# A post-norm transformer layer on one core: the attention rewritten as one written-out schedule, with its stacks copied from SBUF to SBUF by GpSimd

### What is the reference?

```python
x = layernorm(x + attention(x))          # x: (16, 256, 128); 16 heads of 8; k and v through a latent of 32
    # q = x @ Wq + bq;  latent = x @ Wl + bl;  k = latent @ Wk + bk;  v = latent @ Wv + bv
    # softmax(q k^T * 8**-0.5) v, heads joined, @ Wo + bo
x = layernorm(x + moe(x))                # 8 experts, each takes the 1024 tokens with its highest gate
    # S = sigmoid(xt @ Wg).T;  G, I = top_k(S, 1024)
    # out = (gelu(xt[I] @ W1 + b1) @ W2 + b2) * G, added back to its tokens
```

### What was edited?

Attention is one list of steps for all engines, written out for all 256 heads, with no loop. At step s TensorE runs first pass s and second pass s - 12; the jobs have fixed steps. Stacks are ordered by term (rows 0 to 31, 32 to 63, 64 to 95) with heads as lanes of 8 rows: `k_pad` holds, for each of four lanes, a copy with zeros in the other lanes, and rows 96 to 99 hold -1 on the lane's own row (`signs`), which only the second pass reads; `q_stack` holds the shifts there. So `k_second` and its copy go, and `shift_t` is a plain ACT copy. The stacks of pairs 1 to 7 are 15 transfers from SBUF to SBUF that POOL issues (`stack_q`, `stack_k`) after it has rounded (a new CAST, L497) and cut q and k; pair 0's come in halves from SP and ACT. SP issues the shifts, x and the weights. x goes straight into `rows`. Wl @ Wk and Wl @ Wv are multiplied at the start, so `latent` goes. The copy of centred rows into `xc_all` goes: they are written back into `rows`. In the expert stage some buffers take the place of others (`hT_flat`, `v_flat`); its instructions stay.

```diff
-PREP_AT = {0: "latent", 4: "q", 2: "k", 12: "v"}
-TURN_AT = {12: "xT"}
-MAX_AT = {1: "max3", 8: "max0", 11: "max1", 13: "max2"}
-TAIL_AT = {5: "norm", 7: "oT", 9: "y", 14: "xcT", 15: "logits"}
...
+K_TERMS, Q_TERMS = ("hi", "lo", "hi"), ("hi", "hi", "lo")
+BANK = {"max": 0, "xT": 0, "q": 0, "k": 0, "v": 0, "bo": 1, "norm": 1, "oT": 1, "y": 1, "xcT": 1, "logits": 1}
+PREP_STEP = {"xT": 3, "q": 7, "k": 11, "v": 15}
+TAIL_STEP = {"norm": 32, "oT": 34, "y": 36, "xcT": 42, "logits": 44}
...
-        q_split = nc.dram_tensor("q_split", [PAIRS, NR, TERMS, DH, NG, 2, SEQ], F32, kind="Internal").ap()
-        k_split = nc.dram_tensor("k_split", [PAIRS, NR, TERMS, DH, NG, 2, SEQ], F32, kind="Internal").ap()
...
-                    for t in hi_terms:
-                        sp.dma_start(dram[pair, :, t].rearrange("r d g s i -> r (d g s i)"),
-                                     hi[:].bitcast(F32)).then_inc(stored, 16)
-                    sp.wait_ge(cut, pair + 1)
-                    sp.dma_start(dram[pair, :, 3 - sum(hi_terms)].rearrange("r d g s i -> r (d g s i)"),
-                                 lo_[:].bitcast(F32)).then_inc(stored, 16)
...
-            def half(h):
-                if h.prep:
-                    store_split(h.n + 1, h.uses)
-                load_shift("max3", h.uses, h.side)
-                if h.ahead:
-                    if h.prep:
-                        sp.wait_ge(k_stored, STORES * (h.n + 2))
-                    sp.wait_ge(first_full, 16 * (h.b + 1))
-                    sp.wait_ge(k_kept, h.b + 1)
-                    load_k(h.n + 1, h.side)
...
-                if h.prep:
-                    sp.wait_ge(q_stored, STORES * (h.n + 2))
-                for r in range(NR):
-                    if h.ahead:
-                        sp.wait_ge(second_full, 16 * h.b + 4 * r + 4)
-                        load_q(h.n + 1, h.side, r)
-                    if r < 3 and h.nxt:
-                        load_shift(f"max{r}", h.uses, h.after)
...
+            def first_half(side, q_sem, k_sems):
+                cols = slice(side * SEQ, (side + 1) * SEQ)
+                sp.wait_ge(first_q_hi, side + 1)
+                for term in (0, 1):
+                    sp.dma_start(q_stack[q_rows(term), 0, :, cols].bitcast(F32), q_hi[:, cols].bitcast(F32)
+                                 ).then_inc(q_sem, 16)
+                sp.wait_ge(first_q_cut, side + 1)
+                sp.dma_start(q_stack[q_rows(2), 0, :, cols].bitcast(F32), q_lo[:, cols].bitcast(F32)).then_inc(q_sem, 16)
...
+                sp.wait_ge(keys_zeroed[0], 4)
+                for c in range(LANES):
+                    lane = slice(32 * c, 32 * c + 32)
+                    if c == 0:
+                        sp.wait_ge(first_k_cut, side + 1)
+                    sp.dma_start(k_pad[k_rows(1, c), 0, c, :, cols].bitcast(F32), k_lo[lane, cols].bitcast(F32)
+                                 ).then_inc(k_sems[c], 16)
...
+            def load_shift(b, t):
+                copied_out(sp, ("max", 4 * b + t))
+                sp.dma_start(q_stack[ROWS_1:ROWS_2, b // 2 % 2, t, b % 2 * SEQ:(b % 2 + 1) * SEQ].bitcast(F32),
+                             shift_t[:, t].bitcast(F32)).then_inc(shift_in[t], 16)
...
+            for b in range(BATCHES):
+                pair, side = divmod(b, 2)
+                for t in range(T_GROUPS):
+                    load_shift(b, t)
+                    if side == 0 and t == 0 and pair + 2 < PAIRS:
+                        load_x(pair + 2)
+                    if b == 1 and t == 1:
+                        sp.wait_ge(keys_zeroed[1], 4)
+                        load_signs(1)
...
-            g.memset(q_stack[:].bitcast(F32), 0.0).then_inc(consts_set, 1)
-            g.memset(k_first[:].bitcast(F32), 0.0).then_inc(consts_set, 1)
-            g.memset(v_ones[:], 0.0).then_inc(hi_done, 1)
...
-                for job, full, hi, lo_, done in (("k", k_full, k_hi, k_lo, k_cut), ("q", q_full, q_hi, q_lo, q_cut)):
-                    copied_out(pool, job, uses_of)
-                    passed(pool, pool_waits)
-                    g.tensor_tensor(lo_[:], full, hi[:].bitcast(F32), ALU.subtract).then_inc(done, 1)
...
+            for c in (2, 3):
+                for t in range(T_GROUPS):
+                    ins = g.memset(k_pad[:, 0, c, t].bitcast(F32), 0.0)
+                ins.then_inc(keys_zeroed[0], 1)
+            for c in range(LANES):
+                for t in range(T_GROUPS):
+                    ins = g.memset(k_pad[:, 1, c, t].bitcast(F32), 0.0)
+                ins.then_inc(keys_zeroed[1], 1)
+            for i in range(2):
+                for side in range(2):
+                    for j in range(2):
+                        ins = g.memset(v_ones[:, i, side, j], 0.0)
...
+                copied_out(pool, (job, pair))
+                if pair > 1:
+                    pool.wait_ge(stack_in[(pair - 1) % 2], stacked_before(pair - 1))
+                else:
+                    pool.wait_ge(after_in, 16 * STACKED)
+                passed(pool, pool_waits)
+                g.tensor_copy(hi[:], full).then_inc(rounded, 1)
+                pool.wait_ge(rounded, pair)
+                g.tensor_tensor(lo_[:], full, hi[:].bitcast(F32), ALU.subtract).then_inc(cut, 1)
...
+                if pair > 1:
+                    pool.wait_ge(second_full, 32 * (pair - 1))
+                pool.wait_ge(q_cut, pair)
+                passed(pool, pool_waits)
+                for term, kind in enumerate(Q_TERMS):
+                    g.dma_start(q_stack[q_rows(term), pair % 2].bitcast(F32),
+                                (q_hi if kind == "hi" else q_lo)[:].bitcast(F32)).then_inc(stack_in[pair % 2], 16)
...
+                pool.wait_ge(k_cut, pair)
+                passed(pool, pool_waits)
+                for c in range(LANES):
+                    for term, kind in enumerate(K_TERMS):
+                        g.dma_start(k_pad[k_rows(term, c), pair % 2, c].bitcast(F32),
+                                    (k_hi if kind == "hi" else k_lo)[32 * c:32 * c + 32].bitcast(F32)
+                                    ).then_inc(stack_in[pair % 2], 16)
...
+            for pair in range(1, PAIRS):
+                add_bo(pair)
+                split(pair, "q", q_full, q_hi, q_lo, q_rounded, q_cut)
+                split(pair, "k", k_full, k_hi, k_lo, k_rounded, k_cut)
+                stack_q(pair)
+                stack_k(pair)
+                copy_v(pair)
...
-                    ins = v.tensor_scalar(shift_t[:, r], bank[0:2 * NG, 0:P], -1.0, None, ALU.mult)
...
+                    ins = s.copy(shift_t[:, t], bank[0:2 * LANES, 0:P])
...
+                if h in (0, 32):
+                    pe.wait_ge(signs_in[n], 16 * LANES)
+                if h > 1:
+                    pe.wait_ge(exp_done, h - 1)
...
+            for step in range(LAST_STEP + 1):
+                for job in JOBS_AT.get(step, ()):
+                    run_job(job)
+                if step < STEPS:
+                    first_pass(step)
+                if 0 <= step - LAG < STEPS:
+                    second_pass(step - LAG)
+                if step >= PV_STEP and (step - PV_STEP) % 4 == 0 and (step - PV_STEP) // 4 < 4 * BATCHES:
+                    pv((step - PV_STEP) // 4)
...
+            permute(wkv[:, 0], wk_nat[:])
```

More of the change, by code:

```diff
@@ L105 @@
-BASE_FIRST = uses(PROLOGUE)
-BASE_MIDDLE = [b + n for b, n in zip(BASE_FIRST, N_FIRST)]
-BASE_LAST_BUT_ONE = [b + (PAIRS - 3) * n for b, n in zip(BASE_MIDDLE, N_MIDDLE)]
-BASE_LAST = [b + n for b, n in zip(BASE_LAST_BUT_ONE, N_LAST_BUT_ONE)]
-BASE_END = [b + n for b, n in zip(BASE_LAST, N_LAST)]
-def numbers(jobs, base):
-    base, out = list(base), {}
-    for job in jobs:
-        out[job] = base[BANK[job]]
-        base[BANK[job]] = base[BANK[job]] + 1
-    return out
-def bank_1_uses_after_xT(jobs):
-    jobs = list(jobs)
-    return sum(BANK[j] == 1 for j in jobs[jobs.index("xT") + 1:])
@@ L126 @@
[L126 to L148 removed]
+LAG = 12
@@ new lines, in schedule, with numbers @@
+def schedule():
+    at = {}
+    for b in range(BATCHES):
+        for t in range(T_GROUPS):
+            at.setdefault(16 * b + 4 * t + 5, []).append(("max", 4 * b + t))
+        for job, step in TAIL_STEP.items():
+            at.setdefault(16 * b + step, []).append((job, b))
+    for n in range(1, PAIRS):
+        for job, step in PREP_STEP.items():
+            at.setdefault(32 * (n - 1) + step, []).append((job, n))
+    return at
+def numbers(at):
+    number, used = {}, [0, 0]
+    for job in [("v", 0), ("bo", 0)] + [job for step in sorted(at) for job in at[step]]:
+        bank = BANK[job[0]]
+        number[job] = used[bank]
+        used[bank] += 1
+    return number
@@ L151, with due @@
+JOBS_AT = schedule()
+NUMBER = numbers(JOBS_AT)
+def due(step, offset):
+    b, rest = divmod(step - offset, HEADS)
+    return b if rest == 0 and 0 <= b < BATCHES else None
 class Count:
```

961 lines of the change are left out of this document (464 added, 497 removed).

### Where does the old version spend its time?

One profiled execution on the slowest core, in us unless ns is written; L12 is line 12 of the kernel. 1 busy time (PEld: TensorE's weight loads), 2 busy tenths in 40 slices (PEclk: granted clock), 3 DMA queues, 4 the chain that ended last, 5 costly groups with the idle time before them and its releaser, 6 DMA issues. The chain is left out here.

```text
span 716.2 us, 11487 instructions
## 1 busy us (share of the span) xinstructions
PE 463.8 (65%) x3477; PEld 354.1 (49%) x3477; DVE 352.1 (49%) x1039; ACT 294.2 (41%) x549; POOL 230.6 (32%) x249
## 2 busy tenths in 40 slices
PE   2248594895968959869499830174888687759000
PEld 1035373663756647557377520143777476648000
DVE  5046374673854738637468348793233323322006
ACT  1106274572754736627456654050433223213005
POOL 7701011020020200201100000155588778777750
PEclk9659798897986979969779955555899878979555
DMA  6143313213122131221310005302144344333354
GB/s 175 65 127 104 109 42 114 63 44 115 50 88 82 33 120 56 68 90 42 109 52 19 2 1 164 93 16 48 36 70 71 76 74 69 49 56 33 30 94 166
DMA packets 53559, 52.21 MB, mean 73 GB/s; under 512 B 5299, under 2 KB 43158, under 8 KB 53526
## 3 DMA queue, kind: packets, MB, share of 16 engines
q1 hardware_dynamic: 41222, 41.04, 18.4%
q0 software_dynamic: 11264, 8.66, 9.3%
q10 hardware_dynamic: 1040, 2.10, 1.0%
HBM read 28.32 MB, written 23.20 MB: 72 GB/s over the span
## 5 line engine op out<-in xcount | busy, mean ns | idle before, releaser
L701 ACT ACTIVATE probs<-banks 128x512 f32<-128x512 f32 x256 | 147.9, 599 | 144.2 <-PE banks L905 141.8
L1092 DVE TENSOR_REDUCE row_max<-banks 128x2 f32<-128x512 f32 x256 | 170.0, 681 | 70.9 <-PE banks L859 69.0
L905 PE MATMUL banks<-q_stack,k_second 128*128 128x256 f32 x512 | 112.7, 305 | 66.2 <-DMA q_stack<-shift_t 63.3
L859 PE MATMUL banks<-k_first,q_stack 128*128 128x256 f32 x512 | 130.2, 342 | 0.7 <-DVE row_max L1092 0.7
L905 PEld LDWEIGHTS banks<-q_stack,k_second 128*128 128x128 f32 x512 | 85.8, 207 | 71.4 <-issue 45.9
L615 POOL DMA_INDIRECT summed<-v_ones,to_index x64 | 100.4, 1568 | 28.7 <-issue 20.5
L859 PEld LDWEIGHTS banks<-k_first,q_stack 128*128 128x128 f32 x512 | 86.4, 210 | 26.5 <-DVE row_max L1092 15.4
L755 ACT ACTIVATE hT<-banks,b_cols 128x512 f32<-128x512 f32 x64 | 42.3, 687 | 110.7 <-PE banks L1027 89.0
L1042 PE MATMUL banks<-w_buf,hT 128*128 128x128 f32 x512 | 69.2, 294 | 10.6 <-ACT hT L755 9.2
L1042 PEld LDWEIGHTS banks<-w_buf,hT 128*128 128x128 f32 x512 | 67.1, 209 | 14.2 <-issue 6.1
L601 POOL DMA_INDIRECT taken<-x_table,from_index x64 | 64.3, 1005 | 29.0 <-issue 23.9
(11 more groups left out here) (197 smaller groups left out, 671.0 us busy)
## 6 DMA issues: line engine op xcount, KB each, us to landing
k_first<-k_split SPq DMA_DIRECT2D x64, 96.0 KB
q_stack<-q_split SPq DMA_DIRECT2D x64, 96.0 KB
k_split<-k_hi SPq DMA_DIRECT2D x16, 256.0 KB
q_split<-q_hi SPq DMA_DIRECT2D x16, 256.0 KB
w_buf<-in_L_ffn_W SPq DMA_DIRECT2D x16, 256.0 KB
x_table<-rows SPq DMA_DIRECT2D x1, 2176.0 KB, 15.5
x_pair<-in_L_attn_x SPq DMA_DIRECT2D x8, 256.0 KB, 5.9
k_split<-k_lo SPq DMA_DIRECT2D x8, 256.0 KB
```

The source lines that it names most:

```text
L701: s.activation(probs[:, 4 * (r % 2) + gg], ps_second[:, k % 2], ACT.Exp, scale=SCALE).then_inc(exp_done, 1)
L859: mm = t_.matmul(o, q_stack[:, side, r, gg, i * P:(i + 1) * P], k_first[:, side, gg], start=True, stop=True)
L905: mm = t_.matmul(ps_second[:, k % 2, j * SEQ:(j + 1) * SEQ], k_second[:, h.side, gg, j * P:(j + 1) * P], q_stack[:, h.side, r, gg], start= ...
L1092: v.tensor_reduce(row_max[:, r, 2 * gg:2 * gg + 2], ps_first[:, FIRST_BANK[k]].rearrange("p (i j) -> p i j", i=2), AX, ALU.max).then_inc(f ...
```

### How long did it take before?

| | us |
|---|---|
| median of 3 runs (lowest, highest) | 707.22 (706.48, 711.65) |
| profiled execution, first to last instruction | 716.2 |
| first instruction to the first second pass (L905) | 57.4 |
| first second pass to the last batch's logits | 363.8 |
| rest: routing, experts, last norm | 295.0 |

### What was expected?

It took TensorE's stops for shifts queued behind SP's stores to bound the attention, and TensorE between stops. 716.2 - 118 (attention sooner) + 3 (late pairs) = 601 us span, 592 as a median; range 570 to 632.

### What happened to the run time?

New time over old: 0.9136, so faster.

The changed kernel takes 646.44 us (median of 4 runs, 645.38 to 648.07), the kernel before 707.41 in the same session: a ratio of 0.9136, 95% interval 0.9084 to 0.9187. So it is faster by 61 us where I had forecast 115, and the time lies outside my range of 570 to 632.

The account below looks back on a forecast made before the run.

Parts of the forecast that it names:

- The old bound: Attention: the shift's 4 KB waits behind six stores in SP's queue, stopping TensorE up to 11.0 us, 63.3 in all.
- The sum: Attention: 42 + 244 x 0.98 = 281, then 11 and 10.7 us; it ends at 303 instead of 421.2, 118 sooner.
- The bandwidth is no matter: Stack transfers of a pair: 1.5 MB at 183 GB/s take under 9 us, spread over 14 of issuing.
- rival 5: Attention: shifts still late because POOL's large transfers fill the same 16 engines; 4 us a pair, 620; 0.16 with another rival.
- GpSimd's transfers: POOL's stack issues: 1.25 us for q, 0.9 for k, 14.6 a pair, landing 2.5 later; 3 us added over seven pairs.
- Rival 4: Attention: POOL transfers so dear that the kernel is slower, above 2.2 us each; 0.06 from 640 up, 0.02 at 714 or more.
- Rival 1: First pass 0 of each pair waits on a POOL stack transfer, stops of 3 to 6 us, say 618; chance 0.24.
- The step: Attention, per head: mean 0.94, -0.03 without `latent`, +0.07 waiting for maxima, makes 0.98 us; ends 0.93 and 1.05.
- Rival 3: Attention: DVE becomes the bound at 1.05 to 1.10 us a step, 609 to 621; chance 0.16 together with another rival.
- Rival 2: DVE not held at the start (-10) or a step costs 0.93 (-12): 570 to 582, say 578; chance 0.16.
- The start: Before attention: POOL's memsets hold DVE's copies until about 16 us, then SP's issues; first second pass at about 42.
- The rest: Routing and experts behind the attention: the same instructions, so 295 us stay; dropping POOL's copy of centred rows changes nothing.

Follow-up runs that it names:

- run 11: Kernel before, with SyncE issuing the fourth group's shift ahead of the six stores instead of behind them; 695.9 us, ratio 0.9794.
- run 3: Changed kernel without the stack transfers of pairs 1 to 7, both passes reading pair 0's keys and queries; 606.5 us, ratio 0.8573.
- run 5: Changed kernel without stacks for pairs 1 to 7, plus SBUF-to-SBUF test transfers of several forms on SyncE's queue; its time says nothing, tests being part of it.
- run 7: Changed kernel without stacks, but GpSimd issues 15 same-sized transfers per pair into unused memory, each piece in its own partition; 606.2 us, ratio 0.8542.
- run 1: Changed kernel with the stack transfers of pairs 1 to 7 issued by SyncE, spread between its shifts, instead of GpSimd; 637.0 us, ratio 0.9011.
- run 8: Changed kernel without stacks for pairs 1 to 7, with DVE's maxima taken over half of the columns; 598.0 us, ratio 0.8423.
- run 4: Changed kernel with GpSimd waiting for DVE's five permutations before its 24 long memsets; 636.3 us, ratio 0.9017.
- run 9: Changed kernel with GpSimd's stacks spaced: q's transfers and three groups of k's each wait for a shift's copy; 612.1 us, ratio 0.8618.

### Why was the prediction right and wrong?

**The old bound and the direction: right, with a correction.** The stops behind SyncE's stores were the bound. But "the shift waited behind stores that have nothing to do with it" was half of it: run 11 puts the shift ahead of them for 14 us, and the reload of q stops TensorE instead. The shift's place in the queue is worth 14 of the 61 us by itself. The rest comes with the new schedule, above all, as I read it, because the way through DRAM is gone; no run takes that part alone.

**The sum, in spans.** I had the attention's end at 303, 3 us for late pairs, 295 behind it and 9 off for the median. It came at 360.27, with 285.3 behind it and 0.9 to the median. The 54 us between are these.

| term | forecast | measured | difference |
|---|---|---|---|
| first second pass | 42 | 47.0 | +5 |
| rest of the attention without stacks | 261 | 274.6 (ends at 321.57, run 3) | +14 |
| what the stacks add | 3 | 38.7 (360.27 - 321.57) | +36 |
| behind the attention, and to the median | 286 | 286.2 | 0 |

**The step that failed is "The bandwidth is no matter: 1.5 MB at the 183 GB/s of the earlier trace rows are under 9 us, spread over the 14 of issuing".** It took the speed of a window in which stores to DRAM and the reads back from it (issued from 302.42 us on) ran together, at a share of 0.52, for transfers within SBUF of another form. These went at 156, 105 and 92 GB/s in the three windows from 128 to 140 us, 118 in the mean, at a share above 1. Run 5 has 132 for q and 66 for k on the hardware queue. With GpSimd's issues of 0.55 to 0.59 us (I had 0.9 to 1.25) the backlog reached a megabyte. The argument against my rival 5, "POOL issues slowly, so no long queue builds up", fell with it, on both sides: the issues are quick, and the queue builds up anyway. That rival named the mechanism, that a shift is late because GpSimd's transfers fill the same engines, and its price of 4 us a pair is what the stops measured (29.0 in seven). That the price fits is partly luck: it was made of half of a pair's eight shifts late by 1 us, and what came was one shift late by 4.1. Its 620 lacks what the stacks cost beside the stops (38.7 - 29.0 = 9.7 us in all), the step and the start. I put the 9.7 down to the half clock that followed each stop (0.50 at 141 us; a mean of 0.93 from 60 to 345 us, against 1.00 without stacks from 60 to 310); no run isolates it. I gave it too small a chance, by an argument on GpSimd where the row needed was one on the transfers.

**GpSimd's transfers.** Issue: a median of 0.59 us for q's first two, 0.55 for the third and for k, so the number of pieces hardly matters and even my lower end of 0.6 was a little high. Rival 4, the first mechanism at a higher price, is out with it. Landing, for which I had 2.5 us from no row: 4.2 to 7.9 for q, 9.8 for k; in a form that keeps the partition it is 2.4 (run 7). The stacks themselves came in time, by luck of two errors of opposite sign. Rival 1 (the first pass waits) did not happen here and did in run 1. No starving of GpSimd's issues by DVE shows: the k issues stay between 547 and 606 ns.

**The step.** 1.04 where I had 0.98. I put +0.07 for waits on DVE; run 8 gives 0.04. TensorE's own work is 1.00 and not 0.91. The error is the base: I averaged 24 heads in 24 us and 18 in 16 of the earlier trace rows, and 18 in 16 is a short window with half a head of play at each end. In the changed kernel a stretch without preparation has 21 heads in 20 us, one with it 17 in 18:

```profile
318.00:338.00 20.00, 11.63 (x21) 1.00 0.01 2
150.00:168.00 18.00, 9.02 (x17) 1.00 0.13 32
```

Rival 3 (DVE the bound) is out by run 8: DVE's waits are worth 9 to 11 us, and my sum had 17 (244 x 0.07) for them. Rival 2's quicker step of 0.93 is out as well.

**The start.** That DVE would be held by all of GpSimd's memsets was right, and run 4 is its proof. The rows, to be read beside the earlier trace rows:

```profile
5.40 11.70 DVE L1079 COPY bias_perm<-bias_rows 1x64 f32<-1x64 f32 x4
...
12.76 3.75 POOL L453 MEMSET v_flat<- 128x512 f32 x8
...
23.95 7.60 ACTq L635 DMA_DIRECT2D k_pad<-k_hi  x8
...
31.60 0.47 ACT L626 ACTIVATE q_hi<-banks,bias_cols 128x256 fp32r<-128x256 f32 x1 [7.67 <-issue]
...
32.10 3.63 SPq L347 DMA_DIRECT2D q_stack<-q_hi  x2
```

Of the 5 us too few, 3.6 are ACT's. It issues eight transfers (7.60 us) before it rounds the second half, so SyncE's last 15 issues begin at 32.1 and not at 28.5. I had costed SyncE's issues and forgotten ACT's. The other 1.4 are the 15 issues themselves, which took until 45.16, 13.1 us and not 11.7. The rule of the Trainium skill (SBUF — State Buffer, Who interferes with whom) that I weighed, that DVE and GpSimd exclude each other for an instruction, would let DVE in at a border. Then the second pass would have begun at 31 to 33; but DVE got in at none of the borders from 5.4 to 16.5.

**The rest.** 295 us behind the attention were the profiled run's, with a hold in it: DVE waited 8.4 us (490.8 to 499.2) for nothing that the trace names. Run 11 has the same code there and takes 286.0. My subtracting 9 for the median met this by its sum.

### What carries over to other kernels?

Price a transfer by a row of its own form: here the same bytes in another form took three times the engines' time, on either queue. A small urgent transfer can be late behind what was issued before it on another queue of the core, so count the megabytes that stand issued and not landed at its moment, and space the large ones around it: a few waits on GpSimd were worth 34 us here. And when the first of several waits at one bottleneck is taken away, look for who stands next in the same line before counting its length as gain.

### What did the runs show of the hardware?

- Transfers within SBUF on the hardware queue (run 5): 365 GB/s from 128 partitions to the same 128; 132 for several in a row from 128 into 32 partitions, one alone 394 for 0.4 us and then 80; 180 for two from 32 partitions into 32 others in pieces of 8 KB; 66 for transfers of 64 KB into 8 partitions, at half of the engines.
- On the software queue q's and k's transfers together went at 156, 105 and 92 GB/s at full engines, and spaced (run 9) k's at 84.
- A transfer of 4 KB on the hardware queue moved no packet for 6.5 us while the software queue had 1.1 MB issued ahead of it, at a DMA share of 1.07 (changed kernel).
- An issue of a direct transfer takes GpSimd 0.55 us for 64 KB and 0.55 to 0.59 for 256 KB; SyncE took 0.67 and about 0.6 for the same (run 1).
- DVE's small copies in SBUF were held from 5.4 to 16.6 us across the borders of GpSimd's memsets (changed kernel); with 24 memsets behind the copies, the first second pass began at 36.17 and not 46.97 (run 4).
